# First loads in order of need on one queue, x of the first batch by tiles, and constant products on TensorE

**Profile.** One profiled execution on the slowest core, in us unless ns is written; L12 is line 12 of the kernel. 1 busy time (PEld: TensorE's weight loads), 2 busy tenths in 40 slices (PEclk: granted clock), 3 DMA queues, 4 the chain that ended last, 5 costly groups with the idle time before them and its releaser, 6 DMA issues.

```text
span 807.2 us, 12293 instructions
## 1 busy us (share of the span) xinstructions
PE 765.6 (95%) x4012; PEld 394.4 (49%) x4013; DVE 424.9 (53%) x638; ACT 393.7 (49%) x831; POOL 236.8 (29%) x277
## 2 busy tenths in 40 slices
PE   3998989999999999999999999999999999999993
PEld 2554533333433435344343436556565656666662
DVE  1559787777778676877767126633222222222220
ACT  1553467766667775777766951011233333333331
POOL 2684451311122121222113130473123232222222
PEclk9999999999999999999999999999999999999997
DMA  8476663333442234333220035594122323232221
GB/s 231 155 220 197 177 204 93 100 100 100 107 86 69 65 84 106 101 100 73 73 62 3 9 125 189 153 320 166 29 46 44 46 46 46 46 46 46 43 43 19
DMA packets 58560, 80.06 MB, mean 99 GB/s; under 512 B 8721, under 2 KB 45329, under 8 KB 58513
## 3 DMA queue, kind: packets, MB, share of 16 engines
q1 hardware_dynamic: 49408, 68.13, 30.4%
q0 software_dynamic: 7152, 9.34, 7.2%
q10 hardware_dynamic: 1952, 1.98, 1.1%
HBM read 49.86 MB, written 29.56 MB: 98 GB/s over the span
## 4 chain that ended last, share of the span: by engine, by line
PE 79%; DVE 12%; issue 3%; ACT 2%; DMA 2%; POOL 1%; DVEq 0%; ACTq 0%; POOLq 0%
PE ps L1382 17%; PE ps L1243 11%; PE ps L1227 9%; DVE maxes L738 9%; PE ps L1396 8%; PE ps L1208 7%; PE ps L1407 7%; PE ps L1182 4%; PE ps L1416 3%; PE ps L1389 2%; PE ps L1281 2%; PE ps L1257 1%; PE ps L1211 1%; PE ps L1371 1%; ACT arena L564 1%
## 5 line engine op out<-in xcount | busy, mean ns | idle before, releaser
L738 DVE TENSOR_REDUCE maxes<-ps 128x2 f32<-128x1024 f32 (+3 forms) x256 | 252.7, 1022 | 76.6 <-PE ps L1211 40.4
L564 ACT ACTIVATE arena<-ps 128x512 f32<-128x512 f32 (+3 forms) x512 | 239.8, 519 | 94.2 <-PE ps L1227 90.7
L1227 PE MATMUL ps<-arena 98*128 98x512 bf16 (+3 forms) x512 | 168.7, 343 | 4.2 <-ACT arena L564 3.4
L1208 PE MATMUL ps<-arena 96*128 96x512 bf16 (+3 forms) x512 | 156.2, 340 | 7.0 <-DVE maxes L738 6.9
L1382 PE MATMUL ps<-arena 128*128 x312 | 147.2, 595 | 0.0
L1243 PE MATMUL ps<-arena 128*32 128x512 f32 (+3 forms) x1024 | 115.9, 524 | 2.6 <-issue 1.2
L1227 PEld LDWEIGHTS ps<-arena 98*128 98x128 bf16 x512 | 48.5, 97 | 139.7 <-ACT arena L564 122.1
L1116 POOL DMA_INDIRECT out<-arena x39 | 60.6, 1553 | 183.6 <-ACT arena L660 180.7
L901 DVE SCALAR_TENSOR_TENSOR arena<-arena,ps 128x512 f32<-128x512 f32 x39 | 26.8, 688 | 138.7 <-ACT arena L649 138.7
L1062 POOL TENSOR_SCALAR_AFFINE_SELECT arena<-arena 128x512 f32<-128x512 f32 x64 | 40.8, 637 | 134.8 <-ACT arena L564 134.4
L1382 PEld LDWEIGHTS ps<-arena 128*128 128x128 f32 x312 | 55.6, 190 | 41.8 <-issue 40.3
(11 more groups left out here) (144 smaller groups left out, 737.7 us busy)
## 6 DMA issues: line engine op xcount, KB each, us to landing
stacks<-arena SPq DMA_DIRECT2D x32, 384.0 KB, 2.6
arena<-stacks SPq DMA_DIRECT2D x64, 192.0 KB, 3.6
arena<-in_We SPq DMA_DIRECT2D x24, 512.0 KB, 8.1
arena<-stacks SPq DMA_DIRECT2D x64, 128.0 KB, 3.5
arena<-routed_rows SPq DMA_DIRECT2D x39, 129.0 KB, 2.1
arena<-stacks SPq DMA_DIRECT2D x64, 64.0 KB, 3.7
routed_rows<-pad SPq DMA_DIRECT2D x9, 387.0 KB, 4.6
xall<-in_x SPq DMA_DIRECT2D x4, 512.0 KB, 9.3
```

The lines of the kernel that those rows point to most:

```text
L564: act.activation(prob[:, v % 4, h, q0:SEQ], ps[:, b_bank(b, g, h)[0], q0:SEQ], ACT.Exp, scale=SCALE).then_inc(exp_done, 1)
L738: dve.tensor_reduce(maxes[:, r, y, 2 * pair:2 * pair + 2, qt], ps[:, slot:slot + 2, 0:keys], AX, ALU.max).then_inc(a_maxed, 1)
L1208: mm = pe.matmul(ps[:, slot + s, 0:keys], stk[0:ROWS, g, 2 * y, h, P * qt:P * qt + P], stk[0:ROWS, g, 2 * y + 1, h, 0:keys], start=True, s ...
L1227: pe.matmul(ps[:, bank, q0:SEQ], stk[0:STACKED, g, 2 * y + 1, h, P * j:P * j + P], stk[0:STACKED, g, 2 * y, h, q0:SEQ], start=True, stop=T ...
```

**Old kernel.**

- time, median of 3: 809.92 us (809.11 to 809.94)
- the profiled execution: 808.95 us, its span 807.2 us
- granted TensorE clock, mean: 0.995
- TensorE matmul busy (PE): 765.6 us, 95%
- VectorE (DVE): 424.9 us, 53%
- ScalarE (ACT): 393.7 us, 49%
- GpSimd (POOL): 236.8 us, 29%
- the chain that ended last: PE 79%, DVE 12%, issue 3%, ACT 2%, DMA 2%

**Task.**

```python
def xattn(x, cross_input):            # after layernorm(x)
    q, k, v = x @ Wq + bq, x @ Wk + bk, x @ Wv + bv
    y = softmax(causal(q k^T) * scale) v
    qc = x @ Wcq + bcq
    kc, vc = cross_input @ Wck + bck, cross_input @ Wcv + bcv
    y = y + softmax(qc kc^T * scale) vc
    return y @ Wp + bp
x = x + tanh(g_xattn) * xattn(layernorm(x), ctx)
x = x + tanh(g_ffn) * ffn(layernorm(x))      # (shared + top 2 of 8 experts) / 3
```

**Modification.** x of the first batch is loaded tile by tile on SyncE's queue, with a semaphore for each, and its statistics wait tile by tile. Loads that stood in ScalarE's queue (weights 3 and 2, the context's weights, row parameters, output weights, biases of the values, the router's weights) move to SyncE's queue, some of them between the first batch's stores. The context is loaded per batch. In the first batch it is transposed before output 5 rather than before output 1. The first transposes wait for each normalized tile by itself, and the second set goes to another PSUM bank. Before them TensorE does 27 products of a constant tile, 128 by 512 columns in bf16, that nothing reads.

```diff
+WARM = 27
...
+        def context_at(b):
+            return 1 if b else 5
+
+        def tr_bank(b, k):
+            return A_BANK + 1 if (b, k) == (0, 1) else TR_BANK
...
-            sp.dma_start(xall[:, 0:QT, :], x_tiles[:, 0:QT, :]).then_inc(x_in[0], 16)
-            sp.wait_ge(x_in[0], 16)
-            sp.dma_start(ctx_sb, ctx_tiles).then_inc(ctx_loaded, 16)
-            for b in range(1, BATCH):
+            for t in range(QT):
+                sp.dma_start(xall[:, t, :], x_tiles[:, t, :]).then_inc(x_tile_in[t], 16)
+            for t in range(QT):
+                sp.wait_ge(x_tile_in[t], 16)
+
+            def load_x(b):
                 sp.dma_start(xall[:, QT * b:QT * b + QT, :], x_tiles[:, QT * b:QT * b + QT, :]).then_inc(x_in[b], 16)
+
+            def load_context(b):
+                sp.dma_start(ctx_sb[:, QT * b:QT * b + QT, :], ctx_tiles[:, QT * b:QT * b + QT, :]).then_inc(ctx_loaded[b], 16)
+
+            sp.dma_start(wproj[:, 3], w_proj[:, 3]).then_inc(proj_in[3], 16)
+            load_x(1)
+            load_context(0)
+            sp.dma_start(wproj[:, 2], w_proj[:, 2]).then_inc(proj_in[2], 16)
+            sp.dma_start(wcross, w_cross).then_inc(proj_in[4], 16)
+            load_context(1)
...
                     sp.dma_start(stacks[b, t].rearrange("s (m d) h q -> m (d h) s q", m=2)[half],
                                  parts[:, r]).then_inc(parts_out[r], 16)
+                    if b == 0 and n in (0, 2):
+                        load_x(2 + n // 2)
+                        load_context(2 + n // 2)
+                    if b == 0 and n == 4:
+                        sp.dma_start(row_sb[:], row_params.partition_broadcast(P)).then_inc(row_params_in, 16)
+                        sp.dma_start(wp_sb[:], w_out).then_inc(late_in, 16)
+                    if b == 0 and n == 6:
+                        sp.dma_start(value_biases[:], row_params[0:2 * DM].rearrange("(t k p) -> p t k", t=2, k=KT),
+                                     allow_slow_non_contiguous=True).then_inc(value_biases_in, 16)
+                        sp.dma_start(wg_sb[:], Wg.rearrange("(k p) n -> p k n", p=P)).then_inc(late_in, 16)
...
             act.dma_start(wproj[:, 1], w_proj[:, 1]).then_inc(proj_in[1], 16)
-            act.wait_ge(x_in[0], 16)
-            act.dma_start(wproj[:, 3], w_proj[:, 3]).then_inc(proj_in[3], 16)
-            act.dma_start(row_sb[:], row_params.partition_broadcast(P)).then_inc(row_params_in, 16)
-            act.dma_start(wproj[:, 2], w_proj[:, 2]).then_inc(proj_in[2], 16)
-            act.dma_start(wcross, w_cross).then_inc(proj_in[4], 16)
-            act.dma_start(wp_sb[:], w_out).then_inc(late_in, 16)
-            act.dma_start(value_biases[:], row_params[0:2 * DM].rearrange("(t k p) -> p t k", t=2, k=KT),
-                          allow_slow_non_contiguous=True).then_inc(
-                value_biases_in, 16)
-            act.dma_start(wg_sb[:], Wg.rearrange("(k p) n -> p k n", p=P)).then_inc(late_in, 16)
...
-                    if i == 1:
+                    if i == context_at(b):
                         copy_transposes(b, 2)
...
             def first_stats(c):
-                dve.wait_ge(x_in[c], 16)
+                if c:
+                    dve.wait_ge(x_in[c], 16)
                 for n in range(QT * c, QT * c + QT):
+                    if not c:
+                        dve.wait_ge(x_tile_in[n], 16)
                     dve.bn_stats(stats[:, n], xall[:, n]).then_inc(stats_done, 1)
...
+            pe.wait_ge(consts_ready, 5)
+            for _ in range(WARM):
+                pe.matmul(ps[:, A_BANK], ones_b[:], ones_b[:].unsqueeze(1).to_broadcast([P, QT, P]), start=True, stop=True)
             pe.wait_ge(consts_ready, 11)
...
             def to_columns(b, k):
-                if NTR * b + k:
+                if NTR * b + k > 1:
                     pe.wait_ge(trT_ready, NTR * b + k)
                 for t in range(QT):
+                    if b == 0 and k == 0:
+                        pe.wait_ge(xn_ready, t + 1)
...
-                    if i == 1:
-                        if b == 0:
-                            pe.wait_ge(ctx_loaded, 16)
+                    if i == context_at(b):
+                        pe.wait_ge(ctx_loaded[b], 16)
                         to_columns(b, 2)
...
-            pe.wait_ge(xn_ready, QT)
             to_columns(0, 0)
             to_columns(0, 1)
```

More of the change, by code:

```diff
@@ L248, in ahead @@
             return sem(name), n
-        consts_ready, bias_in, row_params_in, late_in, ctx_loaded = (
-            sem(n) for n in ("consts_ready", "bias_in", "row_params_in", "late_in", "ctx_loaded"))
+        consts_ready, bias_in, row_params_in, late_in = (
+            sem(n) for n in ("consts_ready", "bias_in", "row_params_in", "late_in"))
+        ctx_loaded = [sem(f"ctx_loaded{b}") for b in range(BATCH)]
         proj_in = [sem(f"proj_in{t}") for t in range(5)]
         x_in = [sem(f"x_in{b}") for b in range(BATCH)]
+        x_tile_in = [sem(f"x_tile_in{t}") for t in range(QT)]
         shared_w_in, expert_w_in = sem("shared_w_in"), sem("expert_w_in")
@@ L506, in copy_transposes @@
                     act.wait_ge(mm_done, len(OUTPUTS) * b - (0 if k == 2 else 4))
-                act.copy(xnT[:, k] if k < 2 else ctxT, ps[:, TR_BANK]).then_inc(trT_ready, 1)
+                act.copy(xnT[:, k] if k < 2 else ctxT, ps[:, tr_bank(b, k)]).then_inc(trT_ready, 1)
             def middle_part(s):
@@ L1133, in _ @@
                 pe.sem_inc(s, n)
+            pe.wait_ge(consts_ready, 5)
+            for _ in range(WARM):
+                pe.matmul(ps[:, A_BANK], ones_b[:], ones_b[:].unsqueeze(1).to_broadcast([P, QT, P]), start=True, stop=True)
             pe.wait_ge(consts_ready, 11)
             def to_columns(b, k):
-                if NTR * b + k:
+                if NTR * b + k > 1:
                     pe.wait_ge(trT_ready, NTR * b + k)
                 for t in range(QT):
+                    if b == 0 and k == 0:
+                        pe.wait_ge(xn_ready, t + 1)
                     src = xn[:, t, P * k:P * k + P] if k < 2 else ctx_sb[:, QT * b + t]
-                    mm = pe.transpose(ps[:, TR_BANK, P * t:P * t + P], src, ident[:])
+                    mm = pe.transpose(ps[:, tr_bank(b, k), P * t:P * t + P], src, ident[:])
                 mm.then_inc(tr_done, 1)
```

**Forecast.** It took TensorE as last in a serial chain for the first 25 us, then full. Gains of 3.1 and 3.6 us, less 0.44, sum to 6.2, less some 0.3 for the stores' queue: 804.0 us, range 802.4 to 806.8.

**Outcome.** New time over old: 0.9941, so faster.

The kernel after takes 804.34 us, the median of 11 runs (803.27 to 808.88), against 809.92 us before (11 runs, 808.14 to 813.21). The medians are 5.6 us apart. The ratio formed from all runs is 0.9941, 95% interval 0.9925 to 0.9958, or 0.6% faster; it is the smaller figure of the two (4.8 us) because three of the eleven runs took 807.6 to 808.9 us. The profiled execution took 803.69 us with a span of 802.0 us and a mean granted TensorE clock of 0.995.

The account below looks back on a forecast made before the run.

Parts of the forecast that it names:

- The constant products: Before the first transposes: 27 products from about 1.9 us, eight slow and 19 fast, end at 9.6; all slow, 13.8.
- the row that was named for it: Profile row cited for the constant products' price: a bf16 product of 512 columns takes 0.22 us fast.
- The projections at full pace: First four outputs on TensorE: 10.5 us before, should take 4 * 1.72 = 6.9, another 3.6 us gained.
- An earlier first projection: Start of the first batch on TensorE: first projection at 11.4 instead of 14.52, 3.1 us earlier.
- x by tiles: First batch's statistics on VectorE: only the last of four stands behind the last landing, saving 1.41 * 3/4, about 1.05 us.
- The context: Between first and second output of the kernel before: TensorE sits until the context has landed; this wait is removed.
- The stores' queue: SyncE's queue, with some 2.2 MB of loads between the stores: costs some 0.3 us of the gain.
- the way to 812 us: Small loads hold stores in SyncE's queue, ScalarE waits for free parts, TensorE loses over 6 us: 812 us; slower, chance 0.03.
- the 0.44 us of the context's transposition: Later in the first batch on TensorE: the context's transposes come back for 0.44 us, set against the gain.

**Why the prediction was right, and where it was not.**

The prediction was 804.0 us in a range of 802.4 to 806.8, and 804.34 was measured. The main cause of the gain is that TensorE starts the first batch earlier and at full pace: the first projection of batch 1 starts at 30.94 us instead of 36.42, 5.48 us earlier, and that lasts (an expert's weights, loaded at 470 us, are asked for 5.77 us earlier, the profiled span is 5.2 us shorter, and the median time falls by 5.6 us).

**The constant products: right, also in size, with some luck.** The 27 products that keep TensorE busy until x is there were to end at 9.6 us, eight slow and 19 fast; they end at 9.62, eight at 0.43 us and the rest at 0.21 to 0.29. The price of a fast one, 0.22 us, did not follow from the row that was named for it (four in 1.03 us, 0.26 each). And eight was one outcome of several: in the six profiles of kernels with the products, which all start them at 1.90 us, between seven and twelve were slow and they ended at 9.29 to 10.36 us. Taking them out of the kernel after put batch 1 back by 2.67 us, to 33.61, and the time up from 804.34 to 807.08 us; that the two amounts agree is partly chance, since its profile loses another 1.4 us at a place far behind the start, told below. Put alone into the kernel before, they brought batch 1 forward by only 1.66 us, and the median, 808.51 us, is not clear of that of the kernel before (ratio 0.9985, 0.9969 to 1.0001).

**The projections at full pace, 3.6 us: nearly.** The first 16 pieces took 24.99 - 14.52 = 10.47 us before and 7.13 after, 3.34 us less.

**An earlier first projection, 3.1 us: 2.58 measured.** The step that was mis-sized is x by tiles, taken as three quarters of the statistics, 1.05 us. The single load had landed when the statistics began at 6.17; the last of the four tiles came only for the statistics at 6.73, each of which stands alone at 0.43 us. The normalization starts 0.42 us earlier (8.96 against 9.38). With x in one load again, beside the new order of the loads, that load was in use only at 6.35, the normalization started at 9.55 and batch 1 0.60 us later (31.54).

**The context, wrongly read.** The prediction said that in the kernel before TensorE sat between the first and second output until the context had landed. In the chain of waits before, the first output's four pieces run from 14.52 for 3.78 us, to 18.30, where the transposition takes over without a gap; the context had come by 17.5.

```profile
18.30 0.85 PE ps L1142 x4
```

The wait did not exist as long as TensorE was slow. It appears when only TensorE is made faster: with the products alone its weight loads waited 1.57 us for the context. With the new loads and the later context added to the products, batch 1 came forward by another 1.90 us; the two were not separated. So the parts need each other, and the steps in batch 1's start, each from one profile of a kernel that was run, add up to the whole (in the kernel of the third line it holds for a profile in which the clock stayed up; another began batch 1 at 35.85):

| kernel | batch 1 starts, us | step |
|---|---|---|
| before | 36.42 | |
| with the constant products | 34.76 | 1.66 |
| and the new loads, the context later | 32.86 | 1.90 |
| and the overlapped transposes in two banks | 31.54 | 1.32 |
| and x by tiles (the kernel after) | 30.94 | 0.60 |

**The stores' queue, 0.3 us and the way to 812 us: not seen.** The DMA engines are 0.86 busy from 25 to 30 us where they were 0.24, and the rest of batch 0 takes as long as before but for the 0.44 us of the context's transposition, which the prediction had.

**What it had no term for: the clock falling again.** The kernel with the products and the new loads but no overlap had batch 1 only 1.9 us behind the kernel after in its first profile, yet its median was 808.63 us, 4.3 us behind. Two things bear on it. First, at the start of attention one VectorE instruction (gate times bias, 128 by 256) sometimes takes 3.06 us instead of 1.31 and ends only behind a clearing by GpSimd; TensorE waits 1.1 us for VectorE's next results, and in three of the four profiles with the long form the clock fell behind that wait. The stretch from batch 1's start to the first load of an expert's weights shows the price, and that little else behind the start differs:

| profile | long form (3.06 us) | falls of the clock behind batch 1's start, to 470 us | stretch, us |
|---|---|---|---|
| before | no | 0 | 438.89 |
| after | no | 0 | 438.60 |
| after, with GpSimd's wait | no | 0 | 438.74 |
| products and new loads, with GpSimd's wait | no | 0 | 438.77 |
| after without the products | yes | 0 | 439.99 |
| after with x in one load | yes | 1 | 441.58 |
| products and new loads | yes | 1 | 441.94 |
| before with the products | yes | 2 | 443.15 |

Second, the clock can fall in the start itself, between the products and the projections. With GpSimd made to wait until the VectorE instruction is done, so that the long form can't occur, the kernel with the products and the new loads still took 807.32 us, against 804.12 us for the kernel after with the same wait. In its profile TensorE was busy 1.21 of the 3 us between 10 and 13, the clock fell to 0.5, and batch 1 began at 35.85 us, 3.0 us later than in the profile without the wait, where the first 20 us have the same instructions and the clock stayed up. The kernel before with the products alone had such a fall in its profile too (TensorE busy 1.55 us in those 3). The overlapped transposes and x by tiles, 1.92 us in their two steps, stand for 3.2 us between the two medians with the wait. That they also keep the clock up, by filling the gap in which it falls, is a reading and not shown: it rests on these two profiles with a fall and on the clocks of the other executions (with the wait, nine of ten at 0.992 or less without the overlap and none of five with it; without the wait, nine of ten against three of eleven), and the 3.2 us are uncertain by some 2 us, by the intervals of the two ratios (0.9959 to 0.9987 and 0.9912 to 0.9956). Where the three slower executions of the kernel after, at 807.6 to 808.9 us, lost their time stays open, as no profile of one was taken.

**What to carry to other kernels.**

Work that only keeps TensorE busy while the first data come is worth the half pace that the first real work would have had, but it pays in full only if the work behind it follows without a gap and finds its other operands there: look again for the transfers that a slow TensorE had been hiding. When an edit at the start of a kernel moves the total by more than it moves the first stage, compare the landmarks along the trace one by one; here one place 70 us behind the start, not touched by the edit, cost 1.4 us in one profile and about 3 us in two others, where the clock fell behind it. And take more than one profile of a start in which TensorE works thinly: the same instructions began batch 1 at 32.86 us in one and at 35.85 in the other. A load cut into tiles gains only what the last tile's consumer no longer has to do after the last landing, minus how much later that landing is.

**What the runs showed of the hardware.**

- The column of the granted clock read 1.00 in the first 5 us of TensorE's work although the weight loads stood 0.43 us apart for 512 columns and then 0.21; the later falls (0.50 to 0.62 in windows of 3 to 4 us) it did show. The same products, started at 1.90 us in six profiles, doubled their pace at about 4.8 us in the earliest and 7.0 us in the latest.
- The clock fell after thin work on TensorE in two profiles and not in a third: busy 1.21 of the 3 us from 10 to 13, the next 16 pieces took 10.18 us; busy 1.55, the clock of the next 3 us was 0.62; busy 1.09, it stayed at 1.00 and the 16 pieces took 7.13 us. The first and third have the same instructions up to there, so such a start has more than one time. With 2.21 us busy it was at 1.00 in the three profiles taken.
- A VectorE instruction of SBUF operands that became ready within 0.01 us of a GpSimd instruction ended either about 0.15 us behind it (1.31 us in all) or as far behind the next GpSimd instruction (3.06 us), four profiles each, nothing in between; in two of the four short ones a semaphore kept the next GpSimd instruction back. In the normalization, with GpSimd idle, four VectorE instructions of that shape took 1.38 us together. The Trainium skill, "SBUF — State Buffer", section "SBUF: two separate sides", says that a GpSimd instruction and a VectorE instruction in a mode that uses two ports take a shared pair of ports by an exclusive lock for a whole instruction, and the other blocks fully; the durations agree, though no run shows in which mode the instruction was. They add that a VectorE instruction can wait behind two GpSimd instructions in a row.
